# Sorted expert blocks: expert numbers packed eight to a word, down weight halves side by side, the sums of the halves on VectorE

## The chip, the cores and the metric

The kernel runs on one core of a Trainium2 chip. The metric is the device time of one execution in microseconds (us), lower is better. PE is TensorE (its weight loads are the rows called PEld, its instruction sequencer PEldq), DVE is VectorE, ACT is ScalarE, POOL is GpSimd, SP is SyncE, which issues DMAs.

## The reference

Four layers of cross attention with a different feed-forward block after each. Only the first feed-forward block, a mixture of experts, is touched. For 2048 tokens of width 128 it computes:

```python
logits = x_normed @ gate_w + bias            # 8 routed experts
top2 = the two experts with the largest logits (ties by index)
w = sigmoid(logits[top2]) / sum(...)
routed = sum over top2 of w_e * (gelu(x_normed @ up_w[e] + up_b[e]) @ down_w[e] + down_b[e])
shared = gelu(x_normed @ sw_up + sb_up) @ sw_down + sb_down
```

`up_w[e]` is 128 x 512, `down_w[e]` 512 x 128. The result is normalised and added to the residual with a gate.

## The kernel before

Every product is made of three fp16 products: a number is split into a high and a low fp16 part, and `product3` (L823 to L827) issues high x high (L825), high x low (L826) and low x high (L827) into one PSUM accumulation. Each MATMUL has its own weight load.

The expert stage is `experts()` on each engine. First comes the shared expert, in four chunks of 512 tokens ("turns"): PE `up` and `down`, ACT `turn` (gelu and the high part), DVE `split` (the low part, L163 called through `low`) and `combine` (L2168). In the middle of it DVE does the routing: `router_logits`, `choose`, `positions` (they end in `IDX`, the row of each token in the sorted list, which releases POOL's 32 `scatter` DMAs, L699), and then `block_tables` (L2118 to L2136): `ETAB`, the expert of each of 46 sorted blocks as a column offset, and `BT`, the gelu biases and scales of each block. Only then does DVE reach `split(0)`, for which PE's `down(0)` waits.

After the shared expert come 46 sorted blocks of 128 rows, 23 for each half of the batch, each with one routed expert. They are loaded in groups of four (the last group of a half has three; `GROUPS`): SP `load_group` (L508), PE `sorted_transposes(q)` (L1170), ACT `sorted_hi` (L1558), DVE `sorted_lo` (L2181). Then for each block j:

- PE `sorted_up(j)` (L1177): a load of the expert's offset from `ETAB` into a register (L1180), and 12 matmuls 128x128 whose weights are addressed by that register;
- ACT `sorted_gelu(j)` (L1566): 4 activations 128x128; DVE `sorted_split(j)`: high part (L2190) and low part (L163);
- PE `sorted_down(j)` (L1190): 12 matmuls 128x128, now the expert's weights are the moving operand, addressed by the same register.

The order on PE is written out by hand: transposes of a group four blocks ahead (`LEAD`), `sorted_up(j + 2)`, `sorted_down(j)`. ACT copies a whole group's result out of PSUM (`sorted_out`, L1576), SP stores it (`store_group`), and POOL's `gather` brings the rows of each token back. After blocks 4, 9, 14 and 19 PE also does the routed bias of a chunk. From block 35 on DVE does, between the splits, the sum, norm and residual of chunks 0 and 1 for the next attention layer (`gathered`, `expert_update`, `chunk_stats`, `normed`). Before the first sorted block PE runs 24 matmuls 128x512 that compute nothing (`keep_awake`, L831), while group 0 is loaded.

`order(...)` on DVE is an instruction followed by a wait for it.

## Time and profile before

| | us |
|---|---|
| median of 3 runs | 863.74 (863.32 to 866.3) |
| the profiled execution | 864.7 |
| its span | 863.0 |
| PE busy, matmuls | 637.4 (74%) |
| PE busy, weight loads | 487.5 (56%) |
| DVE busy | 634.0 (73%) |
| ACT busy | 445.1 (52%) |
| POOL busy | 310.2 (36%) |

The chain of waits that ended last covers only the last few per cent of the span in this profile, so the stage has to be read from the timeline. The routing and the shared expert lie between 166 and 211 us of the span, the sorted blocks between 216 and 365 us. A line number in a row is that of the kernel before. In the timeline, "[0.58 <-ACT ...]" is the idle time of the engine just before the row and what ended it. Matmuls overlap: what counts for PE's pace is the distance between starts, not the duration of one.

### The profile page before, as it was taken

The numbers are of one execution on the slowest core, as the hardware profiler recorded it, in microseconds if no ns is written. First come the engines' busy times: TensorE is split into PE (matmuls) and PEld (weight loads), VectorE is DVE, ScalarE is ACT, GpSimd is POOL, SyncE is SP. The second block draws the span as 40 slices with busy tenths as digits, with TensorE's granted clock in tenths as the row PEclk, the third lists the DMA queues.
The fourth block names the chain that finished last, engine by engine and source line by source line (L and its number), as shares of the span: only waits on it lengthen the run. The fifth ranks groups of instructions, "written<-read, shape, count | busy, mean of one in ns | idle before, by whom it ended". The sixth has DMA issues, their size and how long they took to land. (4 is left out here: it accounts for less than half of the span.)

```text
span 863.0 us, 21738 instructions
## 1 busy us (share of the span) xinstructions
PE 637.4 (74%) x7951; PEld 487.5 (56%) x7951; DVE 634.0 (73%) x1646; ACT 445.1 (52%) x895; POOL 310.2 (36%) x396
## 2 busy tenths in 40 slices
PE   0578897629788888668877977799988506588882
PEld 0356686416566666556756756688874205267661
DVE  5888877695445547779887556776768997778977
ACT  2346696344455654425554663366555644166661
POOL 4650199057300150062565573333320200244333
PEclk9999999759999998769898999999999857689995
DMA  6586352102111130141531002133201000222201
GB/s 240 139 256 167 91 152 70 25 22 89 39 47 51 54 90 14 44 110 45 161 99 51 9 18 65 22 91 91 63 4 25 0 0 1 73 57 70 55 4 50
DMA packets 106840, 59.40 MB, mean 69 GB/s; under 512 B 75529, under 2 KB 102066, under 8 KB 106354
## 3 DMA queue, kind: packets, MB, share of 16 engines
q1 hardware_dynamic: 97186, 44.51, 18.5%
q0 software_dynamic: 9552, 13.50, 5.7%
q8 instruction: 68, 1.11, 0.5%
q14 instruction: 34, 0.28, 0.1%
HBM read 38.92 MB, written 24.78 MB: 74 GB/s over the span
## 5 line engine op out<-in xcount | busy, mean ns | idle before, releaser
L1500 ACT ACTIVATE PR<-bank 128x512 f32<-128x512 f32 x256 | 151.4, 593 | 140.8 <-PE bank L957 79.6
L1930 DVE TENSOR_REDUCE NM<-bank 128x4 f32<-128x512 f32 x256 | 173.6, 681 | 52.4 <-PE bank L884 49.4
L955 PE MATMUL bank<-SQ,SK 128*128 128x128 f16 x1024 | 136.3, 225 | 19.1 <-DVE NHL L163 18.3
L884 PE MATMUL bank<-SK,SQ 128*128 128x128 f16 x1024 | 116.2, 230 | 21.6 <-DVE NM L1930 9.5
L825 PE MATMUL bank<-REGION 128*128 128x128 f16 (+1 forms) x432 | 97.9, 234 | 45.1 <-DVE REGION L163 24.0
L786 POOL DMA_DIRECT2D SQ<-NMR x128 | 69.6, 546 | 126.1 <-DVE NMR L163 115.5
L884 PEld LDWEIGHTS bank<-SK,SQ 128*128 128x128 f16 x1024 | 83.4, 104 | 47.5 <-issue 13.0
L955 PEld LDWEIGHTS bank<-SQ,SK 128*128 128x128 f16 x1024 | 94.9, 101 | 23.5 <-DVE NHL L163 20.4
L826 PE MATMUL bank<-REGION 128*128 128x128 f16 (+1 forms) x432 | 96.7, 232 | 0.1
L827 PE MATMUL bank<-REGION 128*128 128x128 f16 (+1 forms) x432 | 96.7, 231 | 0.0
L971 PE MATMUL bank<-PR,VAF 128*32 128x128 f32 x2048 | 85.8, 286 | 11.8 <-DVE X L1960 11.0
L825 PEld LDWEIGHTS bank<-REGION 128*128 128x128 f16 (+1 forms) x432 | 43.2, 100 | 66.2 <-issue 38.6
L1566 ACT ACTIVATE REGION<-bank,BT 128x128 f32<-128x128 f32 x184 | 68.9, 468 | 15.8 <-PE bank L827 15.8
L957 PE MATMUL bank<-NHL,SELW 128*128 128x128 f16 x512 | 75.2, 227 | 0.0
L971 PEld LDWEIGHTS bank<-PR,VAF 128*32 128x32 f32 x2048 | 49.4, 111 | 28.3 <-issue 10.3
L957 PEld LDWEIGHTS bank<-NHL,SELW 128*128 128x128 f16 x512 | 52.4, 102 | 0.2
L831 PE MATMUL bank<-WAH 128*128 128x512 f16 x68 | 19.3, 443 | 41.4 <-DVE SCAL L2275 37.6
L699 POOL DMA_INDIRECT xsort<-REGION,IDX x32 | 35.0, 1092 | 40.1 <-DVE IDX L2116 30.7
L2190 DVE TENSOR_SCALAR REGION<-REGION,BT 128x512 f16<-128x512 f32 x46 | 22.5, 490 | 34.7 <-ACT REGION L1566 34.1
L826 PEld LDWEIGHTS bank<-REGION 128*128 128x128 f16 (+1 forms) x432 | 43.9, 102 | 6.2 <-issue 0.3
L827 PEld LDWEIGHTS bank<-REGION 128*128 128x128 f16 (+1 forms) x432 | 44.1, 102 | 2.9 <-issue 0.3
L1743 DVE TENSOR_TENSOR PJL<-PJ,PJH 128x512 f16<-128x512 f32 x32 | 30.7, 960 | 20.3 <-ACT PJ L1405 20.1
(363 smaller groups left out, 1542.7 us busy)
## 6 DMA issues: line engine op xcount, KB each, us to landing
SK<-kscr SPq DMA_DIRECT2D x64, 128.0 KB, 2.5
SQ<-qscr SPq DMA_DIRECT2D x232, 32.0 KB, 2.2
kscr<-PJH SPq DMA_DIRECT2D x32, 128.0 KB, 2.4
qscr<-PJH SPq DMA_DIRECT2D x32, 128.0 KB, 2.1
xsort<-q_const_in POOLq DMA_DIRECT2D x16, 184.0 KB, 2.8
REGION<-xsort SPq DMA_DIRECT2D x10, 256.0 KB, 3.2
ysort<-REGION SPq DMA_DIRECT2D x10, 256.0 KB, 2.4
REGION<-up_w_in SPq DMA_DIRECT2D x3, 768.0 KB, 5.5
```

Source lines behind the costliest of these rows:

```text
L699: pool.indirect_dma_start(xsort[h], bass.IndirectOffsetOnAxis(IDX[:, k, b:b + 1], 0), sorted_input(b), None).then_inc(scattered[h], 16)
L786: pool.dma_start(SQ[32 * j + 7:32 * j + 12:4, b % SLOTS, j, :], NMR[8 * j:8 * (j + 1), b % 4, :]).then_inc(max_in[j][b % 2], 16)
L825: pe.matmul(dst, wh, xh, start=start, stop=False)
L826: pe.matmul(dst, wh, xl, start=False, stop=False)
L827: return pe.matmul(dst, wl, xh, start=False, stop=stop)
L884: mm = pe.matmul(dst[:, cols], SQ[:, slot, j, cols], SK[:, slot, cols], start=L != 2, stop=True)
L955: mm = pe.matmul(dst[:, cols], SK[:, slot, cols], SQ[:, slot, j, cols], start=L != 2, stop=L in NEAR)
L957: mm = pe.matmul(dst[:, cols], SELW[:, NG * j + g, :], NHL[:, b % 2, :], start=False, stop=True)
L971: mm = pe.matmul(bank[4 + b % 2][32 * g:32 * (g + 1), P * j:P * (j + 1)], VAF[:, at:at + 32], PR[:, j, P * g:P * (g + 1)], start=True, sto ...
L1500: act.activation(PR[:, m % 4, :], bank[2 + m % 2][:], ACT.Exp, scale=float(DK) ** -0.5).then_inc(exp_done, 1)
L1566: ins = act.activation(GS[:, j % RING, w], bank[j % RING][:, w], ACT.Gelu, bias=BT[:, j, i:i + 1], scale=BT[:, j, NI:NI + 1])
L1930: ins = dve.tensor_reduce(to, bank[n % 2][:].rearrange("p (g t) -> p g t", g=NG), AX.X, ALU.max, negate=True)
```

## The change

Four edits, all in the expert stage.

1. The experts of the blocks are packed, eight numbers of 3 bits to a word of `ETAB` (6 words for 46 blocks). PE loads the six words during the shared expert, two after each of `down(0)` to `down(2)`, and gets the expert of a block from a register with a mask and a shift or a product (`expert_at`).
2. The high and the low half of the down weights lie side by side (`DNF`). `sorted_down` issues, for each of 4 pieces, one matmul 128x256 (high activations x both halves) and one 128x128 (low activations x the high half), instead of three 128x128. High x high with low x high goes to one 128-column half of PSUM, high x low to the other. A block takes 256 PSUM columns, and a bank holds two blocks (`PAIRS`).
3. The copy out of PSUM is a TENSOR_REDUCE on DVE, which adds the two halves, once per pair of blocks, in place of ACT's copy once per group.
4. DVE makes `ETAB` first (`block_experts`), then `split(0)` and `split(1)`, and only then `BT` (`block_columns`). Eight memsets for the powers of 8 are added ahead of `router_logits`. The weights' own splitting on ACT and POOL, in the attention layer before, writes the new layout.

```diff
 STARTS = [BLOCKS * h + i for h, i, _ in GROUPS]
+PAIRS = [(q, i, min(2, size - i)) for q, (_, _, size) in enumerate(GROUPS) for i in range(0, size, 2)]
+FIELDS = 8
+WORDS = -(-2 * BLOCKS // FIELDS)
 RING = 3
 LEAD = 4
...
+def pair_after(j):
+
+    ends = [STARTS[q] + i + size for q, i, size in PAIRS]
+    return ends.index(j) if j in ends else None
...
-        ETAB = sb("ETAB", [P, 2 * BLOCKS], I32)
+        ETAB = sb("ETAB", [P, WORDS], I32)
+        POWERS = sb("POWERS", [P, FIELDS])
...
-        DNH = region(4608, 2304, F16).rearrange("p (e i) -> p e i", e=NE)
-        DNL = region(6912, 2304, F16).rearrange("p (e i) -> p e i", e=NE)
+        DNF = region(4608, 4608, F16)
+        DNH, DNL = (DNF.rearrange("p (e i s t) -> p e i s t", e=NE, i=NI, s=2)[:, :, :, s, :] for s in range(2))
...
-                sp.wait_ge(y_cp, q + 1)
+                sp.wait_ge(y_cp, sum(1 for p, _, _ in PAIRS if p <= q))
...
-                def expert_of(weights, i, e):
-
-                    return weights[:, P * i:NE * CT][:, bass.ds(e, P)]
+                def expert_words(at):
+
+                    for w in range(at, at + 2):
+                        words.append(pe.value_load(ETAB[0:1, w:w + 1], min_val=0, max_val=SHARED ** FIELDS - 1))
+
+                def expert_at(j):
+
+                    word, low_bit = words[j // FIELDS], 3 * (j % FIELDS)
+                    field = (SHARED - 1) << low_bit
+                    if low_bit < 9:
+                        at = (word & field) * 2 ** (9 - low_bit)
+                    else:
+                        at = (word >> (low_bit - 9)) & ((SHARED - 1) * CT)
+                    return pe.snap(at, min_val=0, max_val=(SHARED - 1) * CT)
 
                 def sorted_up(j):
 
                     q, i = group_of(j)
-                    e = pe.value_load(ETAB[0:1, j:j + 1], min_val=0, max_val=SHARED * CT)
+                    e = expert_at(j)
                     pe.wait_ge(xt_lo[1], NC + q + 1)
                     pe.wait_ge(gelu_done, NI * NC + max(j - RING + 1, 0))
                     tok = slice(P * i, P * (i + 1))
                     for n in range(NI):
-                        mm = product3(bank[j % RING][:, P * n:P * (n + 1)], expert_of(UPF, n, e), expert_of(ULF, n, e),
+                        wh, wl = (w[:, P * n:NE * CT][:, bass.ds(e, P)] for w in (UPF, ULF))
+                        mm = product3(bank[j % RING][:, P * n:P * (n + 1)], wh, wl,
                                       XST[:, q % RING, 0, tok], XST[:, q % RING, 1, tok])
                     mm.then_inc(up_mm, 1)
                     return e
 
                 def sorted_down(j, e):
 
-                    q, i = group_of(j)
+                    r, i = pair_of(j), (j - STARTS[group_of(j)[0]]) % 2
                     pe.wait_ge(split_done, NI * NC + j + 1)
-                    if q < 2:
+                    if r < 2:
                         pe.wait_ge(comb_done, NC)
                     else:
-                        pe.wait_ge(y_cp, q - 1)
+                        pe.wait_ge(y_cp, r - 1)
+                    to = bank[4 + r % 2][:, 2 * P * i:2 * P * (i + 1)]
                     for n in range(NI):
                         w = slice(P * n, P * (n + 1))
-                        mm = product3(bank[4 + q % 2][:, P * i:P * (i + 1)], GSH[:, j % RING, w], GSL[:, j % RING, w],
-                                      expert_of(DNF, n, e), expert_of(DLF, n, e), start=n == 0, stop=n == NI - 1)
+                        both = DNF[:, 2 * P * n:2 * NE * CT][:, bass.ds(e * 2, 2 * P)]
+                        pe.matmul(to, GSH[:, j % RING, w], both, start=n == 0, stop=False)
+                        mm = pe.matmul(to[:, 0:P], GSL[:, j % RING, w], both[:, 0:P], start=False, stop=n == NI - 1)
                     mm.then_inc(dn_mm, 1)
...
+                    if n < LAST:
+                        pe.wait_ge(route, 4)
+                        expert_words(2 * n)
                 pe.wait_ge(gelu_done, NI * NC)
                 keep_awake(24, bank[0])
-                pe.wait_ge(route, 4)
                 sorted_transposes(0)
...
-                def sorted_out(q):
-
-                    n = P * GROUPS[q][2]
-                    act.wait_ge(dn_mm, NC + STARTS[q] + GROUPS[q][2])
-                    if q >= 2:
-                        act.wait_ge(y_put[q % 2], 16 * (q // 2 + 1))
-                    act.copy(YS[:, q % 2, 0:n], bank[4 + q % 2][:, 0:n]).then_inc(y_cp, 1)
...
-                    q = group_from(j - 1)
-                    if q is not None and q >= 1:
-                        sorted_out(q - 1)
...
+                def block_experts():
...
+                    ids = SMALL[:, 0:WORDS * FIELDS]
+                    powers = POWERS[:].rearrange("p (o f) -> p o f", o=1).to_broadcast((P, WORDS, FIELDS))
                     order(dve.tensor_tensor(T9, steps, from_, ALU.is_ge))
+                    order(dve.tensor_reduce(SMALL[:, 0:2 * BLOCKS].rearrange("p (h j) -> p h j", h=2), T9[:, :, :, 1:NE], AX.X, ALU.add))
+                    order(dve.memset(SMALL[:, 2 * BLOCKS:WORDS * FIELDS], 0.0))
+                    words = ids.rearrange("p (w f) -> p w f", w=WORDS)
+                    order(dve.scalar_tensor_tensor(out=words, in0=words, scalar=float(SHARED - 1), in1=powers,
+                                                   op0=ALU.min, op1=ALU.mult))
+                    order(dve.tensor_reduce(SMALL[:, 128:128 + WORDS], words, AX.X, ALU.add))
+                    dve.tensor_copy(ETAB[:], SMALL[:, 128:128 + WORDS]).then_inc(route, 1)
+
+                def block_columns():
+
                     order(dve.tensor_tensor(EB, T9[:, :, :, 0:SHARED], T9[:, :, :, 1:NE], ALU.subtract))
-                    order(dve.tensor_reduce(SMALL[:, 0:2 * BLOCKS].rearrange("p (h j) -> p h j", h=2), T9[:, :, :, 1:NE], AX.X, ALU.add))
-                    order(dve.tensor_scalar(ETAB[:], SMALL[:, 0:2 * BLOCKS], float(CT), None, ALU.mult))
                     each_of = EXPERTS[:, 0:SHARED, :].rearrange("p e (o i) -> p o i e", o=1).to_broadcast((P, BLOCKS, NI + 2, SHARED))
...
+                    dve.wait_ge(route, 5)
...
+                def sorted_out(r):
+
+                    q, i, size = PAIRS[r]
+                    dve.wait_ge(dn_mm, NC + STARTS[q] + i + size)
+                    if q >= 2 and i == 0:
+                        dve.wait_ge(y_put[q % 2], 16 * (q // 2 + 1))
+                    rows = YS[:, q % 2, P * i:P * (i + size)].rearrange("p (b d) -> p b d", b=size)
+                    halves = bank[4 + r % 2][:, 0:2 * P * size].rearrange("p (b s d) -> p b d s", b=size, s=2)
+                    dve.tensor_reduce(rows, halves, AX.X, ALU.add).then_inc(y_cp, 1)
...
+                for f in range(FIELDS):
+                    order(dve.memset(POWERS[:, f:f + 1], float(SHARED ** f)))
                 router_logits()
                 choose(0)
                 choose(1)
                 positions()
-                block_tables()
+                block_experts()
                 split(0)
                 split(1)
+                block_columns()
...
+                    if pair_after(j) is not None:
+                        sorted_out(pair_after(j))
```

Where instructions move. On PE, at the start of the block that follows a group's transposes, before (ISA is register arithmetic for an address):

```order
L1170 MATMUL bank<-ID,REGION 128x128 x4
L1180 TENSOR_LOAD ETAB
L1180 ISA x2
L825 ISA
L825 MATMUL bank<-REGION 128x128
L826 MATMUL bank<-REGION 128x128
L827 ISA
L827 MATMUL bank<-REGION 128x128
```

and after:

```order
L1186 MATMUL bank<-ID,REGION 128x128 x4
L842 REGISTER_ALU x2
L842 ISA
L842 MATMUL bank<-REGION 128x128
L843 MATMUL bank<-REGION 128x128
L844 ISA
L844 MATMUL bank<-REGION 128x128
```

The TENSOR_LOAD and its two ISA are gone; one or two REGISTER_ALU stand there. On PE, the first two of four pieces of `sorted_down`, before:

```order
L825 ISA
L825 MATMUL bank<-REGION 128x128
L826 ISA
L826 MATMUL bank<-REGION 128x128
L827 MATMUL bank<-REGION 128x128
L825 ISA
L825 MATMUL bank<-REGION 128x128
L826 ISA
L826 MATMUL bank<-REGION 128x128
L827 MATMUL bank<-REGION 128x128
```

and after:

```order
L1230 ISA
L1230 MATMUL bank<-REGION 128x256
L1231 MATMUL bank<-REGION 128x128
L1230 ISA
L1230 MATMUL bank<-REGION 128x256
L1231 MATMUL bank<-REGION 128x128
```

Three matmuls and two address computations of a piece become two and one. On DVE, from the end of `positions` to `combine(0)`, before (the eight L163 are `split(0)` and `split(1)`, L2168 is `combine(0)`):

```order
L2122 TENSOR_TENSOR PR<-bank,PS 128x414
L2123 TENSOR_TENSOR PR<-PR 128x368
L2124 TENSOR_REDUCE SMALL<-PR 128x46
L2125 TENSOR_SCALAR ETAB<-SMALL 128x46
L2131 TENSOR_TENSOR PR<-PR,EXPERTS 128x1104
L2132 TENSOR_REDUCE BT<-PR 128x138
L2131 TENSOR_TENSOR PR<-PR,EXPERTS 128x1104
L2132 TENSOR_REDUCE BT<-PR 128x138
L163 SCALAR_TENSOR_TENSOR REGION<-REGION,HS 128x512 x8
L2168 TENSOR_SCALAR PR<-bank,WF 128x512
```

and after (L178 is the old L163):

```order
L2145 TENSOR_TENSOR PR<-bank,PS 128x414
L2146 TENSOR_REDUCE SMALL<-PR 128x46
L2147 MEMSET SMALL 128x2
L2149 SCALAR_TENSOR_TENSOR SMALL<-SMALL,POWERS 128x48
L2151 TENSOR_REDUCE SMALL<-SMALL 128x6
L2152 CAST ETAB<-SMALL 128x6
L178 SCALAR_TENSOR_TENSOR REGION<-REGION,HS 128x512 x8
L2156 TENSOR_TENSOR PR<-PR 128x368
L2162 TENSOR_TENSOR PR<-PR,EXPERTS 128x1104
L2163 TENSOR_REDUCE BT<-PR 128x138
L2162 TENSOR_TENSOR PR<-PR,EXPERTS 128x1104
L2163 TENSOR_REDUCE BT<-PR 128x138
```

The splits move ahead of the difference of step tables (L2156) and the two products and sums that make `BT` (L2162, L2163); four small instructions replace the scaling of `ETAB`.

## Rows read from the trace of the kernel before

**Rows 1.** Busy time by stretch: us; busy us (instructions) of PE, PEld, DVE, ACT, POOL; granted clock; DMA.

```profile
219.60:332.90 113.30, 95.67 (x975) 70.30 (x975) 57.48 (x100) 66.76 (x176) 19.88 (x21) 1.00 0.18 52
332.90:363.80 30.90, 21.62 (x202) 17.10 (x202) 27.09 (x88) 14.86 (x38) 0.00 (x0) 0.76 0.10 31
```

**Rows 2.** ACT's gelus in 219.6 to 332.9: count, busy us, mean ns.

```profile
L1566 ACT ACTIVATE REGION<-bank,BT 128x128 f32<-128x128 f32 x153 | 57.4, 466 | 13.6 <-PE bank L827 13.6
```

**Rows 3.** PE's sequencer at line 1180: ns min/median/max, first and last start us.

```profile
L1180 PEldq TENSOR_LOAD <-ETAB x46: 296/302/628, 214.5 to 354.6; - x46
L1180 PEldq FUSED_REGOPS  x46: 151/151/165, 215.1 to 355.0; - x46
L1180 PEldq SEQ_ASSERT  x46: 18/18/28, 215.3 to 355.2; - x46
```

**Rows 4.** Timeline of PE, one block: start us, us, engine line operation.

```profile
310.65 0.23 PE L825 MATMUL bank<-REGION 128*128 128x128 f16 x1 [0.58 <-ACT REGION L1566]
...
311.84 0.23 PE L825 MATMUL bank<-REGION 128*128 x1
...
312.80 0.22 PE L827 MATMUL bank<-REGION 128*128 x1
313.65 0.23 PE L825 MATMUL bank<-REGION 128*128 128x128 f16 x1 [0.63 <-ACT REGION L1566]
```

**Rows 5.** Timeline of PE where its sequencer is ahead, behind a group's transposes.

```profile
259.09 0.66 PE L1170 MATMUL bank<-ID,REGION 128*128 128x128 f32 x4
...
259.58 0.22 PE L825 MATMUL bank<-REGION 128*128 128x128 f16 x1
...
260.19 0.22 PE L827 MATMUL bank<-REGION 128*128 128x128 f16 x1
```

**Rows 6.** Timeline of ACT over one group of four blocks.

```profile
304.95 1.51 ACT L1566 ACTIVATE REGION<-bank,BT 128x128 f32<-128x128 f32 x4
...
316.45 0.59 ACT L1558 CAST REGION<-bank 128x512 f16<-128x512 f32 x1 [3.07 <-PE bank L1170]
316.94 0.81 ACT L1566 ACTIVATE REGION<-bank,BT 128x128 f32<-128x128 f32 x2
```

**Rows 7.** Timeline of DVE in the last blocks, and reduces right after.

```profile
338.25 0.49 DVE L2190 TENSOR_SCALAR REGION<-REGION,BT 128x512 f16<-128x512 f32 x1
...
339.44 0.17 DVE L1812 TENSOR_SCALAR SMALL<-MV 128x4 f32<-128x4 f32 x1
...
354.65 0.69 DVE L1743 TENSOR_TENSOR PJL<-PJ,PJH 128x512 f16<-128x512 f32 x1 [1.59 <-ACT PJ L1405]
356.05 0.49 DVE L2190 TENSOR_SCALAR REGION<-REGION,BT 128x512 f16<-128x512 f32 x1 [0.71 <-ACT REGION L1566]
...
371.40 2.68 DVE L1930 TENSOR_REDUCE NM<-bank 128x4 f32<-128x512 f32 x4
```

**Rows 8.** Timeline of DVE from the block tables to the third turn.

```profile
180.33 0.54 DVE L2123 TENSOR_TENSOR PR<-PR 128x368 f32<-128x368 f32 x1
...
181.88 2.11 DVE L2131 TENSOR_TENSOR PR<-PR,EXPERTS 128x1104 f32<-128x1104 f32 x1
...
188.85 2.74 DVE L163 SCALAR_TENSOR_TENSOR REGION<-REGION,HS 128x512 f16<-128x512 f32 x4
...
196.42 0.75 DVE L2168 TENSOR_SCALAR PR<-bank,WF 128x512 f32<-128x512 f32 x1 [2.18 <-PE bank L827]
...
200.34 2.79 DVE L163 SCALAR_TENSOR_TENSOR REGION<-REGION,HS 128x512 f16<-128x512 f32 x4
```

**Rows 9.** POOL's line 699: ns min/median/max, first and last start us; landing.

```profile
L699 POOL DMA_INDIRECT xsort<-REGION,IDX x32: 963/968/2682, 180.7 to 224.1; - x32
...
DMA to landing us min/median/max: 2.2/2.5/3.6
```

**Rows 10.** Timeline of POOL and SP where the shared expert ends.

```profile
203.61 0.97 POOL L699 DMA_INDIRECT xsort<-REGION,IDX  x1 [0.30 <-issue]
...
211.39 5.98 SPq L517 DMA_DIRECT2D REGION<-xsort  x4
```

30 lines of the change are left out of this document (16 added, 14 removed).

## The prediction

> **What bounds the kernel now.** I read the busy time by stretch first. The sorted blocks are the long part of what the change touches: from 219.6 to 332.9 us PE is busy 95.67 of 113.3 us, while DVE is busy 57.48 and ACT 66.76, at a granted clock of 1.00 (the higher of the two levels, 2.4 GHz) [rows 1]. In it ACT runs 153 gelus, four to a block, so 38 blocks pass in 113.3 us: 2.98 us a block [rows 1, 2]. In the stretch behind, 332.9 to 363.8, DVE is busy 27.09 of 30.90: there DVE sets the pace, not PE.
>
> Then the timeline of PE for one block, to see what the busy time is made of. The 12 matmuls of `sorted_up` start at 310.65, those of `sorted_down` at 311.84, the last of them at 312.80, and the next block's first at 313.65: 1.19 + 0.96 + 0.85 = 3.00 us [rows 4]. The 0.85 us is no wait for data. Three instructions of PE's sequencer stand in it, the load from `ETAB` (302 ns), its arithmetic (151) and a check (18), 0.47 us by themselves and more with the gaps between them [rows 3]. Nor are the matmuls at their own pace. In 1.19 us twelve start, 99 ns each. Behind a group's transposes, where PE is held back and its sequencer has run ahead, eleven steps of the same kind take 260.19 - 259.58 = 0.61 us, 55.5 ns each [rows 5]. So in a block it is the sequencer, with its register load and its address arithmetic, that PE waits for; the array could do the 24 matmuls in 1.33 us.
>
> Last the timeline of ACT over a group. From 304.95 to 316.94 four blocks pass in 11.99 us, which is four times PE's 3.00, and ACT idles 3.07 us ahead of the group's copy because PE's transposes come late [rows 6]. ACT and DVE wait for PE here.
>
> **The register load.** It goes from all 46 blocks; one or two register instructions come in its place. The trace has none of that name. By the nearest rows one costs 18 ns (the check) to 151 ns (the fused arithmetic) [rows 3], so a block pays 0.02 to 0.30; I take 0.16. Of the 0.85 us, what follows the check stays (the wait on semaphores, the first address). 0.85 less the 0.47 of the three is 0.38, and I put 0.14 of it on the gaps between them, 0.24 on what stays. A block then pays 0.40 and saves 0.45 us. The six remaining loads stand behind `down(0)` to `down(2)`, two each, about 1.2 us of sequencer time a turn (twice the 0.85 less the 0.24). PE waits for DVE's splits there; cost 0, and up to 1.2 if that cover were gone.
>
> **The down product.** A piece goes from three matmuls of 128 columns to one of 256 and one of 128. The columns are the same, 4 x 3 x 55.5 = 0.67 us a block at the pace of [rows 5]; one address and one matmul less per piece let the sequencer keep up. 0.96 becomes 0.67, saving 0.29 us. Ends: 0 if the pace were the array's, 0.30 if the array were all. `sorted_up` keeps its instructions, and its 1.19 us.
>
> The Trainium skill, in "TensorE: Matmul & The Clock Gate", section "Back-to-back issue gap", speaks against this step: it gives a sustained pace of about 81 ns for each pair of weight load and matmul at 128 columns and 131 ns at 512. By that rule the 87 ns of `sorted_down` would be near the array's own pace; with an estimate of 98 ns for 256 columns from its two figures a piece would take 0.18 us, a block 0.72, and the sum would be 1.9 us higher, 842.3. The 55.5 ns of [rows 5] disagree with its 81, and I go by the row.
>
> **What is exposed by it.** The transposes of a group, 0.66 us [rows 5], lay beside the register load of the next block, since the sequencer worked on while PE transposed. With the load gone PE pays nearly all of it: 0.1 to 0.16 us a block. The transposes and products of the routed bias after four of the blocks lose the same cover; I put 0.04 us a block on them. Together 0.18.
>
> Sum for a block: 2.98 - 0.45 - 0.29 + 0.18 = 2.42 us. Does another engine bound it first? DVE needs 1.19 for a split (338.25 to 339.44), about 0.6 for a group's low part, and now two reduces of a pair at 0.67 each (four from PSUM, the same 512 elements, take 2.68) [rows 7]: 4 x 1.19 + 0.6 + 1.34 = 6.7 us a group, 1.7 a block. ACT needs 4 x 1.4 + 0.6 = 6.2 us a group, its copies gone [rows 6]. Both lie under 2.42. The reduce reads its pairs 128 columns apart, which no row shows; for its cost I take the same 0.67, with 0 below (it may fall wholly into time that DVE waits) and twice that above, which adds 0.34 us a block and leaves DVE still under PE. 38 blocks x 0.56 = 21.3 us less.
>
> **The last eight blocks.** DVE is the bound, and gets six reduces of a pair at 0.67, 4.0 us; the last one, of a single block, lies beside PE's transposes and ACT's copy. DVE idles 1.59 + 0.71 us in this stretch, waiting for ACT [rows 7], which takes up most of that. Net +2.0 (between 0 and +4.0). The very last `sorted_down` is 0.3 shorter: -0.3.
>
> **The front.** The tables. Before, DVE does the difference of steps (180.33, 0.54 us), scales `ETAB`, makes `BT` from 181.88 to 188.85 (6.97 us), and only then splits [rows 8]. After, the difference leaves, and four small instructions at 0.2 each (0.17 us for a tiny one, [rows 7]) stand for the scaling: the splits start at about 181.7, 7.1 us sooner. But the chain does not gain that. Eight splits take 5.4 us, to 187.1; then `BT` and the difference, 7.5 us, to 194.6, where `combine(0)` starts, 1.8 us before its 196.42. Before, DVE had 2.18 us of idle time there, for PE's `down(0)` [rows 8]; that idle time is all it wins. `split(2)` moves from 200.34 to 198.5. ACT, whose third turn waited behind `down(0)`, is now some 7 us ahead, so `split(3)` no longer waits for it: 198.5 + 2.8 + 0.7 (`combine(1)`) + 2.7 = 204.7. `down(3)`, 48 matmuls at 55.5 ns and 0.3 for the start, ends near 207.7, and SP's load of group 0, at 211.39 before, follows it: 3.7 us sooner [rows 5, 8, 10].
>
> That load waits for the sixteenth scatter too, issued at 203.61 and landed 2.2 to 3.6 us later, so by 207.2 [rows 9, 10]: 0.5 us of room. Scatters that DVE's large products stretch (up to 2682 ns against 968, [rows 9]) meet the same products a few us later; if two more of the first sixteen are stretched the room is gone, and the front gains 2 us, not 3.7. The `keep_awake` matmuls move with it. The memsets for the powers lie before PE's logits, for which DVE waits: 0, at most 8 x 0.2 = 1.6. The new layout of the weights, written on ACT and POOL a stage earlier, moves as many elements: 0.
>
> **Sum.** -3.7 - 21.3 + 2.0 - 0.3 = -23.3 us. Behind the sorted blocks everything starts from them (transposes for the next layer, gathers, stacks), so it all moves up. From the profiled execution's 864.7 that makes 841.4. It lay 1.0 above the median of the runs, 863.74, so the forecast for a median is 840.5, its own range 835 to 846.
>
> **The rivals.**
>
> The hand-off at a group's start bounds it (855 us). ACT stands at the group's copy until PE has done `sorted_down` of the block before and the transposes. From one gelu to the one after next that is gelu 1.4, split 1.3, product 0.9, transposes 0.9, copy 0.6: 5.1 us for two blocks. If the other two of a group take PE's 2.4 each and DVE's low part and reduce come on top (1.3), a group takes 11.2, a block 2.79, and only 7.2 us are gained there. For it: the 3.07 us of idle time in [rows 6]. Against: PE works ahead during it, so the two others follow faster than 2.4.
>
> The array's pace is reached more fully (832 us). The register instructions cost next to nothing, and the transposes hide in ACT's and DVE's turns: 2.20 us a block, 29.6 us gained. For it: PE has no other wait in [rows 4].
>
> The packing does not do what it says (851 us). If mask, shift and copying of a register take as long as the load they replace, only the product's 0.29 us a block is left (the transposes keep their cover), 11.0 us. Against: the load alone is 302 ns, double any other row of the sequencer [rows 3].
>
> The clock falls (875 us, slower). PE now does the same columns in bursts with gaps. At half the clock (the lower level, 1.2 GHz) the 24 matmuls of a block take 2.66 us instead of 1.33, and with 0.64 of sequencer time and some 0.5 of hand-off 3.8 a block. It decides once over four tenths of the 38 blocks run so: 2.42 + 0.43 x 1.38 = 3.02, just what is lost and won elsewhere. Two thirds of them would give 3.34, 14 us more than before. For it: the clock was 0.76 in the last blocks, where PE is busy 21.62 of 30.90 us. Against: 1.00 over all of the 113.3 us, with fewer columns per us than there would be now [rows 1].
>
> **Chances.** Forecast 0.60, the hand-off 0.15, the fuller pace 0.14, dear register instructions 0.05, the clock 0.03, no difference for a reason I do not see 0.03. The range 831 to 855 leaves out the clock, the last case, and the farther halves of the hand-off and the fuller pace: about 0.2. A measurement of this kernel tells 0.5%, 4.3 us, from no change; all cases but two are far beyond it. Faster 0.94, same 0.03, slower 0.03.
>
> **What would show it.** No load at the block's start, and 0.4 us between one product's last matmul and the next block's first; four gelu blocks in 9.7 us instead of 11.99; `sorted_down` in 0.67; reduces of 0.68 us on DVE, without a wait for PE ahead of most; SP's first load of sorted rows near 207.7; DVE busy for nearly all of the last eight blocks, which take no less than before. I am wrong if a block takes over 2.7 us, or if DVE idles ahead of its reduces.

## The result, and the profile after

The changed kernel took 830.04 us (median of 4 runs, 829.15 to 832.62) against 863.53 for the kernel before in the same comparison (4 runs, 861.83 to 866.3): a ratio of 0.961, interval 0.958 to 0.965. The forecast was 840.5 and the range began at 831, so the kernel came out faster than predicted, and just outside the range. Two later comparisons gave 834.45 (ratio 0.968) and 833.46 (0.965), which lie inside the range and below the forecast's own 835 to 846. Over the three, the gain is 28 to 33.5 us, where 23.3 were forecast.

The profiled execution took 829.48 us, its span is 827.7. Busy time by stretch, of the kernel after: us; busy us (instructions) of PE, PEld, DVE, ACT, POOL; granted clock; DMA. The first row runs from the first gelu of the sorted blocks over 38 blocks, the second over the last eight, as the two rows of [rows 1] do.

```profile
212.80:299.70 86.90, 76.18 (x832) 62.51 (x831) 65.72 (x113) 61.64 (x166) 22.12 (x23) 0.96 0.24 67
299.70:331.00 31.30, 16.71 (x166) 13.14 (x166) 29.76 (x95) 14.09 (x37) 0.00 (x0) 0.87 0.12 36
```

The 38 blocks take 86.90 us where they took 113.30: 2.29 us a block. The last eight take 31.30 where they took 30.90, and DVE is busy 29.76 of them. The gain is in the blocks that PE paced, and PE is now busy 76.18 of 86.90, 0.88 where it was 0.84.

To see where the rest went I cut each trace at the same instructions (the cast of `IDX`, the gelus of blocks 0, 38 and 45, the first score reduce of the next layer, the end). The lengths in us, worked out from their start times:

```
stretch                         before  before again | after  after again  after third
start .. IDX                    179.62      176.54   | 176.62    179.46      179.45
IDX .. gelu 0                    40.02       40.38   |  36.23     36.24       36.21
gelu 0 .. gelu 38 (38 blocks)   113.21      113.08   |  86.86     85.74       86.89
gelu 38 .. gelu 45               24.85       25.02   |  26.00     26.10       26.02
gelu 45 .. next layer's reduce   13.69       13.69   |  14.24     14.74       14.23
from there to the end           491.56      492.57   | 487.79    488.47      488.43
```

"Before again", "after again" and "after third" are the two kernels unchanged, run once more (below). Between the first "before" and "after" the rows differ by -3.0, -3.8, -26.35, +1.15, +0.55 and -3.8, in sum -35.2 us. The first of these is in a part that the change leaves nearly alone, and it does not belong to the change: "before again" has 176.5 too, and "after again" 179.5. The 1.1 us by which the 38 blocks are shorter in "after again" lie in the first 20 of them (47.53 us, against 48.61 and 48.63). In those, "after" and "after third" have a stretch of 3.4 us at half the clock (247.9 to 251.3 us in "after") that "after again" has not.

A block of the kernel after, from the timeline of PE (start us, us, engine, line, operation; in brackets the idle time and what ended it). Lines 1230 and 1231 are the wide and the narrow matmul of `sorted_down`, 842 to 844 the three of `sorted_up`:

```profile
282.45 0.28 PE L1230 MATMUL bank<-REGION 128*128 x1 [0.67 <-DVE REGION L178]
...
282.62 0.27 PE L1230 MATMUL bank<-REGION 128*128 x1
...
283.06 0.22 PE L1231 MATMUL bank<-REGION 128*128 x1
283.25 0.23 PE L842 MATMUL bank<-REGION 128*128 128x128 f16 x1
...
284.36 0.28 PE L1230 MATMUL bank<-REGION 128*128 x1
...
284.97 0.22 PE L1231 MATMUL bank<-REGION 128*128 x1
285.21 0.23 PE L842 MATMUL bank<-REGION 128*128 128x128 f16 x1
```

The reader can lay it beside [rows 4]. From the last matmul of `sorted_down` (283.06) to the first of the next block (283.25) 0.19 us pass, where 0.85 passed and 0.40 was forecast. `sorted_up` takes 1.11 (283.25 to 284.36), was 1.19. `sorted_down` takes 0.61 from its first start to its last (284.36 to 284.97), pieces 0.17 apart; it was 0.96. The next gap is 0.24. A block that nothing disturbs takes 1.11 + 0.61 + 0.24 = 1.96 us (283.25 to 285.21).

PE's sequencer at line 842, gelu 0 to the last blocks: ns min/median/max, first and last start. This answers to [rows 3]:

```profile
L842 PEldq FUSED_REGOPS  x180: 42/46/46, 212.8 to 325.2; - x180
...
L842 PEldq ALU_OP  x66: 32/36/41, 214.1 to 324.2; - x66
```

The loads of 302 ns are gone from the blocks. The mask and the shift are one or two operations of 32 to 41 ns, the address arithmetic is one of 42 to 46. Their durations are not their price: in the block at 283.25 the second ALU_OP starts at 283.055, the address arithmetic at 283.151 and the matmul at 283.249, about 0.10 us apart.

The timeline of ACT around one group's copy, and the one after it:

```profile
287.66 0.59 ACT L1591 CAST REGION<-bank 128x512 f16<-128x512 f32 x1 [1.76 <-PE bank L1186]
...
296.46 0.59 ACT L1591 CAST REGION<-bank 128x512 f16<-128x512 f32 x1 [1.83 <-PE bank L1186]
```

A group takes 8.80 us here, against 11.99 in [rows 6]. ACT idles 1.83 us ahead of the copy, not 3.07, and still for PE's transposes. But PE waits too now. The lines at which `sorted_down` begins, over the 38 blocks, in the kernel before (L825, where `sorted_up` begins too) and then after (L1230); behind the second bar is the idle time of PE ahead of it and what ended it:

```profile
L825 PE MATMUL bank<-REGION 128*128 128x128 f16 (+1 forms) x296 | 66.5, 227 | 17.5 <-issue 11.0 <-ACT REGION L1566 6.0 <-DVE REGION L163 0.2
```

```profile
L1230 PE MATMUL bank<-REGION 128*128 x144 | 29.4, 284 | 10.0 <-DVE REGION L178 9.8
```

Before, PE waited 0.2 us for DVE's splits in the 38 blocks; after, it waits 9.8 us, in 11 places, about one a group. Behind the copy at 287.66 the chain is the copy, the gelu, and DVE's split, and PE stands 1.05 us for it:

```profile
289.69 0.65 DVE L2231 TENSOR_SCALAR REGION<-REGION,BT 128x512 f16<-128x512 f32 x1
...
290.37 0.75 DVE L178 SCALAR_TENSOR_TENSOR REGION<-REGION,BT 128x512 f16<-128x512 f32 x1
...
291.26 0.28 PE L1230 MATMUL bank<-REGION 128*128 x1 [1.05 <-DVE REGION L178]
```

Within a group PE sets the pace. At its start the hand-off from PE over ACT and DVE back to PE does, for 0.26 us a block on average.

The reduces that add the halves, all 24 of them on DVE, with what they waited for:

```profile
L2223 DVE TENSOR_REDUCE REGION<-bank x24: 414/682/692, 219.7 to 334.0; 128x256 f32<-128x512 f32 x22, 128x128 f32<-128x256 f32 x2
...
  PE bank L1231: 1.4, 2
```

682 ns each, and 1.4 us of waiting in two of them. The 0.67 taken for a strided pair is right.

### The profile page after: what moved, and what is told of

Same layout as the page of the kernel before. It is cut to its first block and busy times, and to the rows that moved or that the text cites. A ratio compares the mean times of both kernels' runs of the same rounds, so it can differ in the third digit from the quotient of the medians.

```text
span 827.7 us, 21158 instructions
## 1 busy us (share of the span) xinstructions
PE 609.3 (74%) x7767; PEld 472.8 (57%) x7767; DVE 645.4 (78%) x1681; ACT 438.8 (53%) x883; POOL 309.4 (37%) x396
## 5 line engine op out<-in xcount | busy, mean ns | idle before, releaser
L1951 DVE TENSOR_REDUCE NM<-bank 128x4 f32<-128x512 f32 x256 | 173.3, 680 | 49.1 <-PE bank L901 45.7
L972 PE MATMUL bank<-SQ,SK 128*128 128x128 f16 x1024 | 133.7, 222 | 15.9 <-DVE NHL L178 15.6
L974 PE MATMUL bank<-NHL,SELW 128*128 128x128 f16 x512 | 72.8, 223 | 0.0
L1599 ACT ACTIVATE REGION<-bank,BT 128x128 f32<-128x128 f32 x184 | 67.0, 469 | 9.7 <-PE bank L844 9.6
L842 PE MATMUL bank<-REGION 128*128 128x128 f16 x248 | 53.0, 234 | 13.6 <-DVE REGION L178 11.5
L1230 PE MATMUL bank<-REGION 128*128 x184 | 38.7, 290 | 26.4 <-DVE REGION L178 26.2
L844 PE MATMUL bank<-REGION 128*128 128x128 f16 x248 | 53.1, 234 | 0.0
L843 PE MATMUL bank<-REGION 128*128 128x128 f16 x248 | 52.3, 231 | 0.0
L1764 DVE TENSOR_TENSOR PJL<-PJ,PJH 128x512 f16<-128x512 f32 x32 | 28.3, 884 | 18.7 <-ACT PJ L1438 18.5
L727 POOL DMA_INDIRECT REGION<-ysort,IDX x24 | 23.0, 959 | 49.1 <-DMA ysort<-REGION 42.1
L1037 PE MATMUL bank<-ID,OC 128*128 128x128 f32 x256 | 39.5, 277 | 2.3 <-DVE XT L1886 1.7
L1540 ACT COPY OC<-bank 128x512 f32<-128x512 f32 x64 | 37.2, 581 | 3.1 <-PE bank L988 3.1
```

The costliest lines, as they stand in the source:

```text
L842: pe.matmul(dst, wh, xh, start=start, stop=False)
L843: pe.matmul(dst, wh, xl, start=False, stop=False)
L844: return pe.matmul(dst, wl, xh, start=False, stop=stop)
L972: mm = pe.matmul(dst[:, cols], SK[:, slot, cols], SQ[:, slot, j, cols], start=L != 2, stop=L in NEAR)
L974: mm = pe.matmul(dst[:, cols], SELW[:, NG * j + g, :], NHL[:, b % 2, :], start=False, stop=True)
L1037: mm = pe.transpose(bank[6][:, P * j:P * (j + 1)], OC[:, b % 2, P * j:P * (j + 1)], ID[:])
```

## The experiments

Each edit makes or undoes one part of the change, or alters one small thing in the changed kernel; the last joins two. The wide product and the reduces on DVE (edits 2 and 3) were only ever moved together. "Words" stands for the packed numbers, "wide" for the down product with its halves side by side.

**The same kernel again.** The kernel before, unchanged, one run. What was expected of it:

> The kernel before, unchanged, for a second profiled execution. In the two profiles on record the first attention layer ends 3.1 us sooner after the change than before it, and half-clock stretches (48.9 to 52.3 us and 100.1 to 103.5 us) stand only in the profile before. Theory A (the half-clock stretches fall by chance, execution by execution): this profile has them at other places or not at all, and the DVE reduce number 56 of the scores starts between 125.8 and 129 us. Theory B (the layout of the weights, written during that layer, takes 3 us): the reduce starts near 128.9 again with the same two half-clock stretches.

It took 863.01 us, and its first stretch is the changed kernel's: 176.54 us to `IDX`. The reduce that was named starts at 125.81 us, and no stretch at half the clock comes before 145.5: the expectation's theory A. The rows of the traces show it. Stretches of 20 us in the attention layer ahead, first of the kernel before (the trace that the prediction rests on):

```profile
40.00:60.00 20.00, 15.90 (x210) 12.58 (x208) 16.63 (x29) 8.01 (x16) 6.93 (x13) 0.91 0.84 250
90.00:110.00 20.00, 17.64 (x258) 13.59 (x256) 14.89 (x46) 13.32 (x28) 4.73 (x6) 0.91 0.35 94
```

and of the same kernel again:

```profile
40.00:60.00 20.00, 15.74 (x217) 12.30 (x216) 17.33 (x30) 8.71 (x17) 6.77 (x13) 1.00 0.78 249
90.00:110.00 20.00, 17.43 (x275) 13.86 (x273) 16.27 (x49) 15.71 (x33) 7.29 (x9) 1.00 0.40 113
```

The granted clock is 0.91 in the one and 1.00 in the other, with the same program and 7 and 17 matmuls more done in the same 20 us. So 3 us of an attention layer hang on the execution, and the -3.0 of the table's first row is not the change's.

**The tables later, alone.** The kernel before with DVE's order changed and nothing else:

```diff
-                block_tables()
                 split(0)
                 split(1)
+                block_tables()
                 combine(0)
```

> The kernel before with the order of DVE alone changed: split(0) and split(1) first, then the whole of the block tables, then combine(0). My step: the shared expert ends 3.7 us sooner, less 0.6 because the expert numbers are made here too: 3 to 4 us faster. Rival (the time of the front is given back at the load of group 0, since scatters are the last to land): 0 to 2 us faster. If the changed kernel's extra gain outside the sorted blocks came from the front: 7 us.

Measured: 859.66 us (12 runs; before 862.72 of 17), ratio 0.9962, interval 0.9946 to 0.9979. `IDX` to gelu 0 is 37.47 us, 2.6 to 2.9 shorter than before, and the 38 blocks are the same (112.93). The reordering by itself is worth about 3 us, as expected. The changed kernel's front is another 1.2 us shorter, and that is not shown to come from the words. The front is 36.24 with the words and the narrow product and 37.38 with the loads back and the wide one (both below), but this run and the one with the loads back have a stretch at half the clock from 19.5 to 26.4 us behind `IDX`, in which DVE's third `combine` waits 2.1 us for PE; the traces with 36.2 have none there. The run with a narrow tail (below) has the changed kernel's front and all its words, a stretch at half the clock from 22.8 to 26.2, and 37.24. So the clock seems to account for about 1 us of it. The trace of this kernel shows SP's load of sorted rows at 208.12, against 211.39 in [rows 10] and 204.49 after, where the execution's whole start lies 3 us earlier.

**The words alone.** The kernel before with the packed numbers (`expert_words`, `expert_at`, and the small instructions on DVE that make six words), the down product narrow, the tables ahead of the splits as before:

```diff
-                    e = pe.value_load(ETAB[0:1, j:j + 1], min_val=0, max_val=SHARED * CT)
+                    e = expert_at(j)
```

> The kernel before with the packed words alone: six register loads, then mask and shift for each block; product, copy and tables as before. Theory A (the load and what follows it cost PE's sequencer 0.66 us a block, 0.85 before against 0.19 seen after the change, and a group's transposes then show with 0.1 to 0.16 a block): 0.5 us a block over 38 blocks, 19 us faster. My step as predicted (0.45 less 0.18): 10 us faster. Rival (the wide product is what gave the extra): under 8 us.

Measured: 846.74 us (842.95 to 850.56), ratio 0.9803 (0.9767 to 0.9839), 16 us faster, between the 10 of the forecast's step and the 19 of theory A. The 38 blocks take 96.85 us, 16.3 less, 0.43 a block; the forecast's two terms for the words, -0.45 for the load and +0.18 for what it exposes, made 0.27. Four blocks, from copy to copy on ACT:

```profile
294.16 0.59 ACT L1580 CAST REGION<-bank 128x512 f16<-128x512 f32 x1 [2.63 <-PE bank L1173]
304.21 0.58 ACT L1580 CAST REGION<-bank 128x512 f16<-128x512 f32 x1 [2.60 <-PE bank L1173]
```

10.05 us against 11.99. On PE, the last matmul of one `sorted_down` and the first of the next block are 0.26 us apart:

```profile
288.57 0.22 PE L830 MATMUL bank<-REGION 128*128 x1
288.83 0.23 PE L828 MATMUL bank<-REGION 128*128 128x128 f16 x1
```

(0.36 at the next block, 290.94 to 291.30.) That is 0.5 to 0.6 less than the 0.85 of [rows 4], with `sorted_down` still at 0.97 (287.60 to 288.57). Over the 20 block starts of the 38 blocks that have nothing else between the two products the median gap is 0.81 us before and 0.35 here: 0.46 less, where 0.45 was forecast. From `IDX` to gelu 0 this kernel took 41.08 us, 0.7 to 1.1 more than before. The small instructions for the words, ahead of the splits here, explain 0.4 of it (the splits start 9.64 us behind `IDX`, not 9.23); the rest is open.

**The product narrow again.** The changed kernel with three matmuls of 128 columns a piece and ACT's copy per group:

```diff
-                        pe.matmul(to, GSH[:, j % RING, w], both, start=n == 0, stop=False)
-                        mm = pe.matmul(to[:, 0:P], GSL[:, j % RING, w], both[:, 0:P], start=False, stop=n == NI - 1)
+                        mm = product3(to, GSH[:, j % RING, w], GSL[:, j % RING, w], both[:, 0:P], both[:, P:2 * P],
+                                      start=n == 0, stop=n == NI - 1)
```

> The changed kernel with the old product: three matmuls of 128 columns for a piece (on the new layout), one sum in PSUM, a group copied out by ACT. Packed words and later tables stay. Theory A (the pace is PE's sequencer, 0.96 against 0.67 us for a block's product): 38 x 0.29 = 11 us slower than the changed kernel, less 1 to 2 in the last blocks where DVE is rid of its reduces: 9 us, so 24 us faster than before. Rival (after the change the hand-off at a group's start sets the pace, so a faster product wins little): 3 us slower than the changed kernel.

Measured: 843.09 us (840.53 to 844.62), ratio 0.975 (0.972 to 0.979), 8.6 to 9.6 us over the changed kernel's two later medians (13 over its first). The 38 blocks take 97.73 us, 10.9 more (0.29 a block; 0.32 against "after again"). The front keeps its 36.24. Gelu 38 to the next layer's reduce takes 24.28 + 13.69 = 37.97, 2.3 us less than with the wide product. So the wide product brings 0.29 a block on top of the words (0.26 to 0.32, by which traces one compares), as forecast, and costs about 2 us in the tail, as forecast. That the 0.29 is met is partly luck: the product itself is 0.35 shorter (0.96 to 0.61) and the median gap behind it 0.16 (0.33 to 0.17), and PE's waits for DVE, 3.7 us in this trace and 9.8 with the wide product, take some of it back.

**The loads back, the product wide.** The changed kernel, each block loading its expert from `ETAB` again:

```diff
-                    e = expert_at(j)
+                    e = pe.value_load(ETAB[0:1, j:j + 1], min_val=0, max_val=SHARED * CT)
```

> The changed kernel with a register load for each block again (46 loads, no packing). Wide product, reduces on DVE and later tables stay. Theory A (the load costs 0.66 us of PE's time a block, partly covering the transposes): 0.5 x 38 = 19 us slower than the changed kernel, so 14 us faster than before. Rival (load and wide product are two halves of one thing, since PE would wait for data anyway): under 10 us slower than the changed kernel.

Measured: 843.81 us (839.77 to 844.55), ratio 0.9753 (0.9714 to 0.9792). The 38 blocks take 95.04 us, 18.0 to 18.2 less than before. The wide product alone is worth 0.48 a block, not the 0.29 of the forecast. PE's timeline and, under it, the sequencer's loads (ns) show how:

```profile
288.65 0.27 PE L1230 MATMUL bank<-REGION 128*128 x1
288.76 0.22 PE L1231 MATMUL bank<-REGION 128*128 x1
289.41 0.23 PE L842 MATMUL bank<-REGION 128*128 128x128 f16 x1 [0.43 <-ACT REGION L1598]
```

```profile
L1207 PEldq TENSOR_LOAD <-ETAB x46: 297/301/494, 210.2 to 334.4; - x46
```

The load takes its 301 ns as ever, but the gap is 0.65, not 0.85. The load of this block starts at 288.57, 0.20 us ahead of the start of the last matmul; in the block of [rows 4] it starts at 312.76, 0.04 ahead. The wide product asks fewer instructions of the sequencer, which runs ahead of the array and does part of the load beside it.

Words and wide product are worth 0.43 and 0.48 alone and 0.69 together, 8.2 us less over 38 blocks than the two added. It is not that both take the same time off the sequencer. The medians over the undisturbed blocks, in us, with PE's waits for DVE's splits in the 38 blocks ("wide product alone" is this run, which also has the later tables):

```
                      gap at a block's start   sorted_down   PE waits for DVE
before                0.81                     0.96          0.2
words alone           0.35                     0.96          3.6
wide product alone    0.67                     0.61          1.6
both (after)          0.17                     0.61          9.8
```

PE's own steps do add: 0.46 for the words and 0.14 + 0.35 for the wide product make 0.95, and both together bring 0.99. What does not add is the wait for DVE's splits, which is 4.8 us longer than the two alone would make it (9.8 + 0.2 - 3.6 - 1.6), over half of the 8.2.

**More register arithmetic.** The changed kernel, where the block's number is doubled and halved again four times, which leaves its value and ends up as one more fused register instruction a block, and a longer one:

```diff
-                    return pe.snap(at, min_val=0, max_val=(SHARED - 1) * CT)
+                    at = pe.snap(at, min_val=0, max_val=(SHARED - 1) * CT)
+                    for _ in range(4):
+                        at = pe.snap(at * 2, min_val=0, max_val=2 * (SHARED - 1) * CT)
+                        at = pe.snap(at >> 1, min_val=0, max_val=(SHARED - 1) * CT)
+                    return at
```

> The changed kernel with one more fused register instruction for each block on PE, ahead of its first matmul, of some 0.15 to 0.3 us. Theory A (PE's sequencer still sets the pace after the change): nearly the instruction's duration and its gap times 38, 6 to 12 us slower than the changed kernel. Rival (hand-offs between ACT, DVE and PE set it now): under 3 us slower.

```profile
L842 PEldq FUSED_REGOPS  x226: 46/57/180, 213.0 to 330.3; - x113
...
L842 PEldq ALU_OP  x67: 32/36/36, 213.4 to 329.1; - x67
```

At a block's start there now stand one fused instruction of 142 to 180 ns and one of 90 to 122, where one of 42 to 46 stood. The median gap there is 0.43 us, not 0.17: 0.26 us of sequencer time were added, 9.9 us over 38 blocks. Four blocks take 9.27 us from copy to copy:

```profile
282.75 0.59 ACT L1595 CAST REGION<-bank 128x512 f16<-128x512 f32 x1 [2.06 <-PE bank L1186]
292.02 0.58 ACT L1595 CAST REGION<-bank 128x512 f16<-128x512 f32 x1 [1.96 <-PE bank L1186]
```

The 38 blocks take 91.12 us, 4.3 more than the changed kernel's 86.86 (4.2 to 5.4 more than its three traces), 0.11 to 0.14 a block, about half of what was added. The other half fell into PE's waits for DVE, which went from 9.8 to 5.4 us. The median is 835.20 (834.73 to 836.96), 0.8 and 1.7 over the changed kernel's 834.45 and 833.46 in the comparisons before and behind it, and 5.2 over its first; it does not decide. By the trace neither expectation held: 4 to 5 us lie between "under 3" and "6 to 12". Register work at a block's start is on the path in the blocks that wait for nothing else, and covered in those that wait for DVE.

**The changed kernel again.**

> The changed kernel, unchanged, once more timed and profiled. Theory A (half-clock stretches fall by chance): 29 to 34 us faster than before, and in its profile the first attention layer ends between 125.8 and 129 us, with half-clock stretches at other places. Theory B: that layer again ends at 125.8, and the layers behind the sorted blocks again take 3 to 4 us less than before.

834.45 us (832.49 to 836.82), ratio 0.9684 (0.9653 to 0.9715), in the same comparison in which the words alone took 846.74. The named reduce starts at 128.33 us, and the trace has half-clock stretches at 49.1 to 52.5 and 100.3 to 103.7, as the kernel before had in its first trace. So the first layer's 3 us are the execution's (theory A). The layers behind the sorted blocks again took 3.1 us less than before (the last row of the table), as theory B has it.

**Fewer filler matmuls.** The group's first transposes wait for the 24 matmuls of `keep_awake`, not for the load of their rows. It was so before the change: the fillers ran from 211.15 to 216.5 there and the first rows had landed at 214.39. PE's timeline of the kernel after ahead of the first group:

```profile
204.25 5.34 PE L848 MATMUL bank<-WAH 128*128 128x512 f16 x24
209.43 0.60 PE L1186 MATMUL bank<-ID,REGION 128*128 128x128 f32 x4
```

SP's load goes out at 204.49 and its first rows are there at 207.5, before PE has done its 24 filler matmuls, behind which the transposes stand. The edit is one number, 14 for 24.

> The changed kernel with 14 instead of 24 of the 128x512 matmuls that only keep PE's clock up. After the change the load of group 0 is issued at 204.49 us of its profile and needs 3 us, while the transposes that use it start at 209.43, when the 24 matmuls are done. Theory: the transposes start about 2 us sooner, everything behind them too: 2 us faster than the changed kernel. Rival (the clock drops when PE idles ahead of the sorted blocks): no gain, or some us slower.

In this trace `IDX` is cast at 178.84, the fillers end at 209.73, and gelu 0 starts at 213.23:

```profile
206.54 3.19 PE L848 MATMUL bank<-WAH 128*128 128x512 f16 x14
```

`IDX` to gelu 0 is 34.38 us, 1.85 shorter, as expected. The rows land at 209.71, so the transposes now wait for both, and fewer fillers still would hardly bring more. The time is 832.41 us (832.01 to 833.9), ratio 0.965 (0.9636 to 0.9664), where the changed kernel in the same comparison has 833.46 (829.57 to 835.88) and 0.965 (0.9625 to 0.9675). The shorter front is seen in the trace; in the time it is not told apart from nothing.

**The tail narrow.** The changed kernel, with the blocks from 35 on back at the narrow product and ACT's copy, so that DVE has no reduces there:

```diff
+NARROW_FROM = 35
...
-                    if pair_after(j) is not None:
+                    if pair_after(j) is not None and not narrow(pair_after(j)):
                         sorted_out(pair_after(j))
```

> The changed kernel, where blocks 35 to 45 have the narrow product (three matmuls for a piece, one sum) and ACT copies their pairs out; blocks 0 to 34 keep the wide product and the reduces on DVE. Theory (DVE sets the pace of the last blocks and its six reduces of 0.67 us cost what the gelu of block 38 to that of block 45 got longer, 1.1 us, and 0.8 behind it): 2 us faster than the changed kernel. Rival (those 1.9 us come from PE's clock or from waits of the next layer's transposes): the same as the changed kernel, or slower, since PE's product is 0.29 us longer a block.

It did not get faster. The median is 836.52 (832.15 to 837.38), ratio 0.9675 (0.9653 to 0.9697), where 2 us less than the changed kernel's 833.46 were expected. Gelu 38 to gelu 45 takes 25.97 us, as with the reduces (26.00), though DVE is busy 1.9 us less in those 31.3:

```profile
302.08:333.40 31.32, 21.71 (x212) 17.39 (x211) 27.87 (x91) 16.43 (x44) 0.00 (x0) 0.80 0.13 39
```

Only gelu 45 to the next layer is 0.3 shorter (13.90). The granted clock of the stretch is 0.80, where it was 0.87 with the wide product, and that disturbs the comparison. Against "after again", whose clock from gelu 38 to gelu 45 is 0.80 too, the way from gelu 38 to the next layer's reduce is 1.0 us shorter (39.87 against 40.84). With 14 fillers on both sides, at a clock of 0.74, the narrow tail has 39.83 against 41.11, 1.3 shorter. So the reduces cost at least 1.0 to 1.3 us of the tail; the narrow product everywhere, with 37.97, leaves about 2 more unexplained. What made this run slow lies elsewhere in its trace: 492.76 us from the next layer's reduce to the end, against 487.8 to 488.5, and a front of 37.24 instead of 36.2.

**Both, beside the changed kernel.** 14 fillers and the narrow tail, with the changed kernel a third time:

> Both: 14 keep-awake matmuls, and the last 11 blocks with the narrow product and ACT's copy. If both theories hold, 4 us faster than the changed kernel and some 33 us faster than before.

> The changed kernel a third time, beside the three above. Theory A (where half-clock stretches fall makes the difference between its two medians so far, 830.0 and 834.5): 29 to 33 us faster than before, the time from the 64th reduce of the scores to the end of the span between 487.8 and 492.6 us. Theory B (the stages behind the sorted blocks really got 4 us shorter): that time is under 488.6 again.

832.54 us (828.87 to 834.33, 5 runs), ratio 0.9633 (0.9616 to 0.9649), against 833.46 and 0.965 (0.9625 to 0.9675, 6 runs). The intervals overlap, and 4 us less were expected. None of the three variants is shown to beat the changed kernel. The third trace of the changed kernel has 488.42 us from the next layer's reduce to the end: in the range of theory A and under the bound of theory B, so it does not decide between the two.

## Why the prediction came out too slow

**What bounds the kernel.** Right for the kernel before. The path in the blocks was PE's sequencer, and the two edits that relieve it brought nearly everything. Block 2.98 us before; 2.42 forecast; 2.29 measured (86.86 / 38; 2.28 as the mean of three traces).

**The register load: the step that failed.** The prediction kept 0.40 us at a block's start (0.24 for the semaphores and the first address, 0.16 for the new instructions) and took all of it for time in which PE stands. The work is there, and its size was right. In nine of the 20 undisturbed block starts of the kernel after, the semaphore wait, two operations and the address arithmetic start 0.22, 0.11 and 0.01 us ahead of and 0.09 us behind the last matmul's start, and the next block's first matmul comes at 0.19: 0.40 us from the first to the matmul, 0.20 for what stays and 0.20 for the two operations (0.10 where there is one). What the prediction had at nothing is the overlap: with the wide product the sequencer is 0.22 us ahead when the last matmul starts, against 0.04 before. So 0.17 us are left of the gap (median), where 0.40 was put; the median before was 0.81, the 0.85 being one block's. With the words alone the lead is 0.04 and the gap 0.36 for the same four instructions, which tells the lead from the instructions. `sorted_up` took 1.11 in the block shown (median 1.14), where "keeps its 1.19" stood, and `sorted_down` 0.61, where 0.67 did. The prediction's own reading of the gap before, three instructions and some fixed cost, also passed over a fourth, a semaphore wait of 51 ns behind the check; it is part of the 0.20 that stays.

**What is exposed by it: wrong in kind.** Forecast were 0.18 us a block, for transposes and the routed bias that the load no longer covers. The transposes hardly show: a block start with four transposes in it has a gap of 0.97 us before and 0.50 after, 0.16 and 0.33 over one without, and the twelve matmuls behind the transposes start within 0.85 us (287.46 to 288.31), not 1.11. What shows is PE's wait for DVE's splits, 9.8 us over the 38 blocks or 0.26 a block, which the prediction's own step had at nothing. That is the hand-off of the first rival, at 0.26 a block and not the 0.37 it was priced at (2.79 - 2.42).

**How the errors add up.** Per block, by the medians: the gap saved 0.64 and not 0.45, the product 0.35 and not 0.29, the wait for DVE cost 0.25 more than before and not 0, and 0.05 are left by difference for transposes, bias and clock, where 0.18 stood. 0.19 + 0.06 + 0.13 - 0.25 = 0.13 us a block, 5 us over 38, which is what lies between 26.35 and 21.3. That the total came so near is luck: the overlap and the wait for DVE are each larger than the difference, and they nearly cancel.

**The words by themselves.** The forecast's net value for them, 0.45 - 0.18 = 0.27 a block, is the term that the run with the words alone tests directly: 0.43. There the 0.45 held (0.46 by the gap) and the 0.18 did not. In the rival "the packing does not do what it says" I had used 0.29 for the product alone; there it is 0.48, since the shorter product lets the sequencer reach the load earlier.

**The down product.** Right in what it brings on top of the words, 0.29 a block, with the luck told above; it takes 0.61 between its first and last start, where 0.67 was put, from 0.96. Where nothing disturbs it, a piece of 256 + 128 columns takes 0.167 us (three in 0.50, 288.31 to 288.81), three times the 55.5 ns of [rows 5]. The forecast went by the row, and the row held. The Trainium skill gives a sustained pace of 81 ns for a pair of weight load and matmul at 128 columns ("TensorE: Matmul & The Clock Gate", "Back-to-back issue gap"). The trace of after disagrees with it once more: behind a group's transposes eleven steps take 0.62 us (287.46 to 288.08), 56 ns each. The wide piece alone tells the two hardly apart, since the 0.18 us estimated from that page's two figures is only 0.01 above the measured 0.167.

**The front.** Right: 3.8 to 4.1 us, forecast 3.7. The load of SP went out at 204.49, 27.87 us behind `IDX`; before it was 211.39 - 179.62 = 31.77. That is 3.9 sooner. The steps held too: `combine(0)` starts 14.9 us behind `IDX` and `split(2)` 18.8, forecast 15.0 and 18.9. It needed a clock that stays up, though: the two variants with the same instructions in the front whose traces have a stretch at half the clock there are 1.0 and 1.1 us longer (37.24 with 24 fillers, 35.50 against 34.38 with 14). The step that I had not seen is that the filler matmuls, not the load, end last, before the change as after it, worth 1.85 us.

**The last eight blocks.** Forecast +2.0 - 0.3; measured +1.15 and +0.55, +1.7. The sum is right, and DVE is busy 29.76 of 31.30 as said. The narrow tail takes back 1.0 to 1.3 us at like clocks, so the mechanism is shown in part.

**Elsewhere.** Forecast nothing; the traces have 3.1 to 4.8 us less from the next layer's first reduce to the end. The first 60 us of it, and the whole, in the kernel before and then after:

```profile
371.40:431.40 60.00, 48.41 (x680) 39.15 (x679) 52.69 (x149) 26.67 (x54) 28.48 (x27) 0.84 0.39 106
371.40:863.00 491.60, 369.87 (x4834) 285.46 (x4832) 382.04 (x1040) 248.21 (x463) 179.38 (x239) 0.89 0.20 50
```

```profile
339.90:399.90 60.00, 47.82 (x681) 38.91 (x679) 52.83 (x149) 26.65 (x54) 28.97 (x27) 0.88 0.39 106
339.90:827.70 487.80, 366.98 (x4835) 283.54 (x4832) 381.11 (x1040) 248.50 (x463) 179.55 (x239) 0.90 0.20 51
```

The work is the same to one matmul in 4834. The granted clock is 0.84 and 0.88 in the first 60 us, 0.89 and 0.90 over all; DVE and ACT are as busy as before to 1 us. The thirteen traces split by one thing, whether the last sorted blocks have the wide product or the narrow one. Time from that reduce to the end, and how much of it is at half the clock, in us:

```
wide in the last blocks     time, at half the clock | narrow in the last blocks   time, at half the clock
after                       487.79   95.3           | before                      491.56   109.3
after again                 488.47   99.3           | before again                492.57   110.3
after third                 488.42   92.5           | tables later, alone         492.42   110.1
the loads back              491.24   98.7           | words alone                 491.78   106.1
more register arithmetic    487.16   91.2           | the product narrow again    492.01   106.3
14 fillers                  489.43   96.9           | the tail narrow             492.76   103.6
                                                    | both                        490.90   108.6
```

All six on the left have less time at half the clock than any of the seven on the right, and five of the six are shorter than all on the right. So these 3 to 5 us seem to belong to the change, by way of the clock, and not to chance alone. No edit was made to test it, and why the tail of one stage should set the clock of the next ones is open.

**The rivals.** The fuller pace (832 us, 2.20 us a block) came nearest in number. Its reason held in part: the register instructions are not next to nothing (0.10 to 0.20 us a block), but over half of the 0.40 at a block's start is hidden, and the transposes are. The hand-off at a group's start does occur, on top of a faster pace than its 855 us assumed. Dear register instructions did not occur. The clock's rival did not either, but it was not absent: 0.96 over the 38 blocks, with two stretches of 3.4 us at half the clock, one of which costs 1.1 us (the comparison with "after again").

**The range.** With 0.14 on the fuller pace at 832 and the floor at 831, any further microsecond was outside it. This kernel's median moved between comparisons from 830.04 to 834.45, so the first one falls outside and the two later ones inside, and a range whose low end is the nearest rival's own time has no room for that. The forecast itself, 840.5, was 6.0 to 10.5 us too slow in all three.

## What to carry to other kernels

When the gap between two bursts of matmuls holds register work, lay out when the sequencer starts each instruction and how far it is ahead when the gap opens: 0.40 us of work showed as 0.17 here, and as 0.36 where the lead was gone. When a change speeds up the engine that sets the pace, ask for which engine it will wait next, and look for that wait in the trace of after even where the total came out well: here it went from 0.2 to 9.8 us, and it is over half of why two edits worth 0.43 and 0.48 us alone gave 0.69 together. And before crediting a few microseconds to a change, cut two traces of the unchanged kernel at the same instructions and lay the half-clock stretches beside them; here one layer moved by 3.1 us on its own.

## What the runs showed of the hardware that was not expected

- A mask or a shift on PE's registers takes 32 to 41 ns and the short address arithmetic 42 to 46, and each moves the start of what follows by about 0.10 us. A register load of 307 ns moves it by 0.37, the fused arithmetic of 151 ns behind it by 0.21 (312.76, 313.12 and 313.33 in the kernel before). A chain of eight more operations fuses into one instruction of 142 to 180 ns and lengthens the next to 90 to 122.
- PE's sequencer runs ahead of the array within a product: with one matmul less per piece the next block's load starts 0.20 us ahead of the last matmul and not 0.04, and the packed words' first instruction 0.22 and not 0.04.
- A DVE reduce that adds two PSUM halves 128 columns apart takes 682 ns for 512 elements a partition, the same as the contiguous score reduces (2.68 us for four).
- The granted clock of a stretch differs between executions of one program (0.91 and 1.00 from 40 to 60 us, and again from 90 to 110), and with it one attention layer by 3.1 us. A stretch of 3.4 us at half the clock cost 1.1 us inside the sorted blocks.
